# A gated four-layer decoder: routing of the third mixture made during the second, router weights spread from bf16 parts, GpSimd's key splitting placed after the routers

## The diff under test

1. In the third mixture the routing leaves its beginning. VectorE computes the weights in the second mixture ahead of expert 2; TensorE turns them after the up product of expert 3 and spreads them in two steps after those of experts 4 and 5, in ring banks of their own order; ScalarE copies them to a table of its own (`weights_of_layer_2`). The third mixture's up products follow its logits directly.
2. In every one of the three, the float32 weight is split by VectorE into three bf16 parts (three more instructions beside the first copy). TensorE turns the parts as bf16 and spreads them by a bf16 product over 24 rows with a 0/1 matrix `pick`. The first two mixtures still turn the float32 weights too, for the bias product.
3. GpSimd's `split_keys` waits for the weights of the first and second mixture, and in the third for the last hidden chunk of expert 0.

```diff
+def early_units(e):
+    return {1: [("parts2", "dve")], 2: [("spread2.0", "act"), ("spread2.1", "act")],
+            3: [("spread2.2", "act"), ("spread2.3", "act")]}.get(e, [])
...
 def unit_order():
...
                 U += up_units(L, n) if n < E else []
+                if L == 1:
+                    U += early_units(e)
...
 # TensorE
+    def turn_parts(out):
+        for b in range(NB):
+            op = pe.transpose(out[:, b * S:(b + 1) * S], M.weight_parts[:, b, :, :].rearrange("p n e -> p (n e)"), M.ident16[0:S, 0:S])
+        return op
+    def spread_pair(out, n):
+        for j in range(2):
+            e = 2 * n + j
+            op = pe.matmul(out[:, j * NT:(j + 1) * NT], M.pick[:, e:e + 1].broadcast_to([WEIGHT_PARTS * E, 128]), M.partsT[:, :],
+                           start=True, stop=True)
+        return op
     def spread_weights(L):
         pe.wait_ge(M.weight_ready.sem, M.weight_ready.at(L))
+        turn_parts(M.wide[0:WEIGHT_PARTS * E, 0, 0:NT // 2].bitcast(BF16)).then_inc(M.parts_filled.sem, M.parts_filled.one(L))
         for b in range(NB):
-            op = pe.transpose(M.wide[0:E, 0, b * S:(b + 1) * S], M.weight[:, b, :], ident[0:S, 0:S])
+            op = pe.transpose(M.wide[0:E, 1, b * S:(b + 1) * S], M.weight[:, b, :], ident[0:S, 0:S])
         op.then_inc(M.weightT_filled.sem, M.weightT_filled.one(L))
-        pe.wait_ge(M.weightT_kept.sem, M.weightT_kept.at(L))
+        pe.wait_ge(M.parts_kept.sem, M.parts_kept.at(L))
         for n in range(E // 2):
+            if n == 1:
+                pe.wait_ge(M.weightT_kept.sem, M.weightT_kept.at(L))
             if n >= 2:
                 pe.wait_ge(M.spread_kept.sem, M.spread_kept.at((L, n - 2)))
-            for j in range(2):
-                e = 2 * n + j
-                op = pe.matmul(M.wide[:, (n + 1) % 2, j * NT:(j + 1) * NT], ident[0:E, e:e + 1].broadcast_to([E, 128]),
-                               M.weightT[:, :], start=True, stop=True)
-            op.then_inc(M.spread_filled.sem, M.spread_filled.one((L, n)))
+            spread_pair(M.wide[:, n % 2, :], n).then_inc(M.spread_filled.sem, M.spread_filled.one((L, n)))
         pe.wait_ge(M.spread_kept.sem, M.spread_kept.at((L, E // 2 - 1)))
+    def early_weights(e):
+        for name, _ in early_units(e):
+            if name == "parts2":
+                pe.wait_ge(M.weight_ready.sem, M.weight_ready.at(2))
+                free(name)
+                op = turn_parts(bank(M, name)[0:WEIGHT_PARTS * E, 0:NT // 2].bitcast(BF16))
+            else:
+                empty("parts2")
+                free(name)
+                op = spread_pair(bank(M, name), int(name.split(".")[1]))
+            op.then_inc(M.filled.sem, M.filled.one(name))
...
         logits(L)
-        if L == 2:
-            spread_weights(L)
...
                 up(L, e + 2)
+            if L == 1:
+                early_weights(e)
...
 # ScalarE
-        if L == 2:
-            keep_spread(L)
...
+            if L == 1 and e >= 2:
+                keep_early(e - 2)
...
 # VectorE
-            dve.tensor_scalar(M.weight[:, :, :], first, tanh, None, ALU.mult)\
-                .then_inc(M.weight_ready.sem, M.weight_ready.one(L))
+            then(dve.tensor_scalar(M.weight[:, :, :], first, tanh, None, ALU.mult))
+            split_weights(L)
+    def split_weights(L):
+        high, middle, low = [M.weight_parts[:, :, n, :] for n in range(WEIGHT_PARTS)]
+        rest = M.weight_rest[:, :, :]
+        then(dve.tensor_copy(high, M.weight[:, :, :]))
+        then(dve.tensor_tensor(rest, M.weight[:, :, :], high, ALU.subtract))
+        then(dve.tensor_copy(middle, rest))
+        dve.tensor_tensor(low, rest, middle, ALU.subtract).then_inc(M.weight_ready.sem, M.weight_ready.one(L))
...
     def mixture(L):
-        route(L)
-        keep_weightT(L)
+        if L < 2:
+            route(L)
+            keep_weightT(L)
         for e in range(E):
+            if L == 1 and e == 2:
+                dve.wait_ge(M.spread_kept.sem, M.spread_kept.at((1, E // 2 - 1)))
+                route(2)
+            if L == 1 and e == 3:
+                keep_early_parts()
...
 # GpSimd
         pool.wait_ge(M.emptied["act"].sem, M.emptied["act"].at(last))
+        if L < 3:
+            pool.wait_ge(M.weight_ready.sem, M.weight_ready.at(L - 1))
+        else:
+            pool.wait_ge(M.hidden_ready.sem, M.hidden_ready.at((2, 0, 3)))
         then(pool.tensor_copy(M.kparts[:, 0, :, :], M.kT))
         then(pool.tensor_tensor(M.kT, M.kT, M.kparts[:, 0, :, :], ALU.subtract))
         then(pool.tensor_copy(M.kparts[:, 1, :, :], M.kT))
         pool.tensor_tensor(M.kparts[:, 2, :, :], M.kT, M.kparts[:, 1, :, :], ALU.subtract)\
             .then_inc(M.k_parts.sem, M.k_parts.one(str(L)))
```

More of the change, by code:

```diff
@@ L52 @@
 PARTS = 3
+WEIGHT_PARTS = 3
 Q_PART = (0, 0, 0, 1, 1, 1, 2, 2)
@@ L186, in small_loads @@
             ("gate_b", [S, 2, E], f, True), ("b2", [E, 2, D], f, False),
+            ("pick", [WEIGHT_PARTS * E, E], f, False),
             ("up_bias0", [128, 2, E, 4], f, False), ("up_bias1", [128, 1, E, 4], f, False),
@@ L308, in place @@
     M.weightT = sb("weightT", [E, NT])
+    M.weight_rest = sb("weight_rest", [S, NB, E])
+    M.weight_parts = sb("weight_parts", [S, NB, WEIGHT_PARTS, E], BF16)
+    M.partsT = sb("weight_parts_turned", [WEIGHT_PARTS * E, NT], BF16)
+    M.pick = sb("pick16", [WEIGHT_PARTS * E, E], BF16)
+    own = sb("weights_of_layer_2", [128, E * NT])
+    M.weight_wides = [M.weight_wide, M.weight_wide, own[:, :].rearrange("p (e t) -> p e t", e=E)]
     M.r_logits, M.r_equal, M.r_first, M.r_second, M.r_place = [
@@ L371, in place @@
     M.weight_ready = steps("weight_ready", [0, 1, 2])
-    M.weightT_filled = steps("weightT_filled", [0, 1, 2])
-    M.weightT_kept = steps("weightT_kept", [0, 1, 2])
-    pairs = [(L, n) for L in range(3) for n in range(E // 2)]
+    M.parts_filled = steps("parts_filled", [0, 1])
+    M.parts_kept = steps("parts_kept", [0, 1])
+    M.weightT_filled = steps("weightT_filled", [0, 1])
+    M.weightT_kept = steps("weightT_kept", [0, 1])
+    pairs = [(L, n) for L in range(2) for n in range(E // 2)]
     M.spread_filled = steps("spread_filled", pairs)
@@ L1093, in route, with keep_early @@
         act.activation(v, M.r_rows[:, 1, :] if L == 0 else v, ACT.Exp).then_inc(M.exp_routed.sem, M.exp_routed.one(L))
+    def keep_early(e):
+        for name, who in early_units(e):
+            if who == "act":
+                n = int(name.split(".")[1])
+                keep(name, M.weight_wides[2][:, 2 * n:2 * n + 2, :], bank(M, name)[:, 0:2 * NT].rearrange("p (e t) -> p e t", e=2))
     def keep_spread(L):
@@ L1098, in keep_spread @@
             act.activation(M.weight_wide[:, 2 * n:2 * n + 2, :],
-                           M.wide[:, (n + 1) % 2, 0:2 * NT].rearrange("p (e t) -> p e t", e=2), ACT.Copy)\
+                           M.wide[:, n % 2, 0:2 * NT].rearrange("p (e t) -> p e t", e=2), ACT.Copy)\
                 .then_inc(M.spread_kept.sem, M.spread_kept.one((L, n)))
@@ L1544, in route, with keep_early_parts @@
             then(dve.tensor_tensor(first, first, second, ALU.add))
-            dve.tensor_scalar(M.weight[:, :, :], first, tanh, None, ALU.mult)\
-                .then_inc(M.weight_ready.sem, M.weight_ready.one(L))
+            then(dve.tensor_scalar(M.weight[:, :, :], first, tanh, None, ALU.mult))
[7 more added lines that the diff above has]
+        dve.tensor_tensor(low, rest, middle, ALU.subtract).then_inc(M.weight_ready.sem, M.weight_ready.one(L))
     def keep_weightT(L):
+        dve.wait_ge(M.parts_filled.sem, M.parts_filled.at(L))
+        dve.tensor_copy(M.partsT[:, :], M.wide[0:WEIGHT_PARTS * E, 0, 0:NT // 2].bitcast(BF16))\
+            .then_inc(M.parts_kept.sem, M.parts_kept.one(L))
         dve.wait_ge(M.weightT_filled.sem, M.weightT_filled.at(L))
-        dve.tensor_copy(M.weightT[:, :], M.wide[0:E, 0, 0:NT]).then_inc(M.weightT_kept.sem, M.weightT_kept.one(L))
+        dve.tensor_copy(M.weightT[:, :], M.wide[0:E, 1, 0:NT]).then_inc(M.weightT_kept.sem, M.weightT_kept.one(L))
+    def keep_early_parts():
+        filled("parts2")
+        dve.tensor_copy(M.partsT[:, :], bank(M, "parts2")[0:WEIGHT_PARTS * E, 0:NT // 2].bitcast(BF16))\
+            .then_inc(done.sem, done.one("parts2"))
     def mixture(L):
-        route(L)
-        keep_weightT(L)
+        if L < 2:
+            route(L)
+            keep_weightT(L)
         for e in range(E):
+            if L == 1 and e == 2:
[3 more added lines that the diff above has]
+                keep_early_parts()
             if e >= 2:
@@ L1559, in mixture @@
             if e % 2 == 0:
-                dve.wait_ge(M.spread_kept.sem, M.spread_kept.at((L, e // 2)))
+                if L < 2:
+                    dve.wait_ge(M.spread_kept.sem, M.spread_kept.at((L, e // 2)))
+                else:
+                    dve.wait_ge(M.emptied["act"].sem, M.emptied["act"].at(f"spread2.{e // 2}"))
```

(8 more changed lines are left out.)

## The computation

```python
x = x + tanh(g_xattn[0]) * L0_xattn(layernorm(x), ctx, ...)
x = x + tanh(g_ffn[0])   * L0_ffn(layernorm(x), ...)   # 8 experts, top 2 of the logits, silu
x = x + tanh(g_xattn[1]) * L1_xattn(layernorm(x), ctx, ctx, ...)
x = x + tanh(g_ffn[1])   * L1_ffn(layernorm(x), ...)   # 8 experts, top 2 of the softmax, relu
x = x + tanh(g_xattn[2]) * L2_xattn(...)
x = x + tanh(g_ffn[2])   * L2_ffn(layernorm(x), expert_indices, expert_weights, w1, w2, bias)
x = x + tanh(g_xattn[3]) * L3_xattn(...)
x = x + tanh(g_ffn[3])   * L3_ffn(...)                 # top 1 with capacity

def _L2_ffn_ref(x, scores, expert_weights, expert_indices, w1, w2, bias):
    ...
    flat_idx = expert_indices.reshape(-1)
    flat_w = expert_weights.reshape(-1)
    order = jnp.argsort(flat_idx)
    ...
    h = gelu(ragged_dot(xs, w1, tokens_per_expert))
    ys = ragged_dot(h, w2, tokens_per_expert)
    ys = ys * flat_w[order][:, None]
```

## The kernel as it stood

| | before |
|---|---|
| runs | 573.46 and 590.57 us, median 582.01 us |
| the profiled execution, its own time | 574.21 us |
| its span, slowest core / fastest core | 572.0 / 565.3 us |
| busy, share of the span | PE 88%, VectorE (DVE) 49%, ScalarE (ACT) 38%, GpSimd (POOL) 11% |
| chain that ended last | PE 74%, DVE 11%, ACT 7%, DMA 3% |
| mean granted TensorE clock, of full speed | 0.937 |
| 104 to 122 us: PE, DVE, POOL busy, clock | 13.50, 10.26, 8.68 us, 0.79 |
| 250 to 268 us: the same | 13.42, 9.97, 8.62 us, 0.81 |
| 371 to 388 us: the same | 7.46, 7.84, 9.88 us, 0.58 |

### Profiler output for the unedited kernel

How to read it: one execution, slowest core, us unless ns; L and a number is a source line. 1 busy time by engine, 2 the same in 40 slices (tenths; PEclk the granted TensorE clock), 3 DMA queues, 4 the chain that set the end, 5 groups by cost and what they waited for, 6 DMA issues and landing times.

```text
span 572.0 us, 9845 instructions; the slowest of 8 cores (565.3 to 572.0 us)
## 1 busy us (share of the span) xinstructions
PE 502.7 (88%) x3896; PEld 437.9 (77%) x3896; DVE 282.2 (49%) x666; ACT 218.8 (38%) x577; POOL 62.1 (11%) x49
## 2 busy tenths in 40 slices
PE   3999999889999987878999789849999999896695
PEld 3887777679999876767999667639999998775442
DVE  3667864543433678744123787452212214776521
ACT  4521655131222288832231376522112122774221
POOL 0400000600000093341000000060000000000000
PEclk9999999869999979977899799958999999999699
DMA  6630206832569930000479994000335999905171
GB/s 169 215 93 2 93 1 202 264 121 111 220 148 117 224 126 1 3 1 0 148 177 116 205 356 184 2 0 1 148 147 201 179 122 334 330 2 165 57 275 37
DMA packets 17717, 75.71 MB, mean 132 GB/s; under 512 B 3808, under 2 KB 11213, under 8 KB 12808
## 3 DMA queue, kind: packets, MB, share of 16 engines
q1 hardware_dynamic: 17672, 75.08, 48.2%
HBM read 66.00 MB, written 0.20 MB: 116 GB/s over the span
## 4 chain that ended last, share of the span: by engine, by line
PE 74%; DVE 11%; ACT 7%; DMA 3%; issue 3%; SPq 0%; DVEq 0%
PE ring L556 35%; PE wide L833 16%; PE ring L571 8%; PE wide L694 4%; PE wide L816 3%; DMA first_matrices<-in_experts 2%; PE wide L720 2%; ACT weights L1035 2%; PE wide L713 2%; PE ring L661 2%; DVE negmax L1303 1%; DVE queries_or_hidden L1311 1%; DVE route_equal L1498 1%; DMA first_matrices<-in_wk 1%; ACT scores_kept L1020 1%
## 5 line engine op out<-in xcount | busy, mean ns | idle before, releaser
L1571 DVE TENSOR_TENSOR queries_or_hidden<-query_parts_or_active,attended_or_weights 128x400 f32<-128x400 f32 x48 | 27.5, 575 | 101.1 <-ACT query_parts_or_active L1126 66.8
L571 PE MATMUL ring<-ident,weights 100*121 100x100 f32 x384 | 65.7, 287 | 11.9 <-ACT weights L1035 10.2
L556 PE MATMUL ring<-xnT,first_matrices 128*128 128x200 f32 x352 | 69.8, 362 | 1.9 <-ACT attended_or_weights L1098 1.2
L556 PEld LDWEIGHTS ring<-xnT,first_matrices 128*128 128x128 f32 x352 | 67.5, 211 | 3.1 <-ACT attended_or_weights L1098 2.3
L571 PEld LDWEIGHTS ring<-ident,weights 100*121 100x121 f32 x384 | 52.3, 189 | 22.2 <-ACT weights L1035 17.7
L556 PE MATMUL ring<-xnT,expert_slots 128*128 128x200 f32 x320 | 56.1, 333 | 0.0
L1303 DVE TENSOR_REDUCE negmax<-ring 100x1 f32<-100x361 f32 x96 | 49.5, 525 | 11.7 <-PE ring L556 11.4
L556 PEld LDWEIGHTS ring<-xnT,expert_slots 128*128 128x128 f32 x320 | 54.6, 190 | 0.0
L1311 DVE COPY queries_or_hidden<-ring 121x300 f32<-121x300 f32 x104 | 47.6, 463 | 12.6 <-PE ring L571 11.9
L1035 ACT ACTIVATE weights<-scores_kept,negmax 100x361 f32<-100x361 f32 x64 | 37.8, 592 | 29.1 <-DVE negmax L1300 29.1
L833 PE MATMUL wide<-queries_or_hidden,first_matrices 128*128 128x200 f32 x256 | 48.2, 346 | 0.0
(11 more groups left out here) (207 smaller groups left out, 774.9 us busy)
## 6 DMA issues: line engine op xcount, KB each, us to landing
first_matrices<-in_experts SPq DMA_DIRECT2D x8, 2048.0 KB, 20.3
expert_slots<-in_experts SPq DMA_DIRECT2D x6, 2048.0 KB, 22.8
keys<-weights SPq DMA_DIRECT2D x48, 180.5 KB, 16.9
first_matrices<-in_experts SPq DMA_DIRECT2D x4, 1536.0 KB, 7.8
expert_slots<-in_experts SPq DMA_DIRECT2D x4, 1536.0 KB, 12.2
first_matrices<-in_experts SPq DMA_DIRECT2D x4, 1024.0 KB, 15.6
expert_slots<-in_experts SPq DMA_DIRECT2D x4, 1024.0 KB, 14.3
matrices<-in_matrices SPq DMA_DIRECT2D x3, 1280.0 KB, 17.4
```

Source lines behind the costliest of these rows:

```text
L556: op = pe.matmul(o, l, r, start=first, stop=last)
L571: op = pe.transpose(o, i, ident[0:rows, 0:rows])
L1571: dve.tensor_tensor(M.hidden[:, e % 2, 2 * u:2 * u + 2, :], a.rearrange("p (j t) -> p j t", j=2), M.weight_wide[:, e:e + 1, :].broadcast_t ...
```

## Measured

The edit saved 3.9% of the run time.

| | before | after |
|---|---|---|
| fastest execution | 573.46 us | 552.4 us |
| median of all executions | 578.0 us (10) | 554.28 us (11) |
| ratio, after to before | | 0.9606, 95% interval 0.9572 to 0.9641 |
| profiled execution, slowest core's span | 572.0 us | 551.2 us |
| mean granted TensorE clock, that core | 0.937 | 0.951 |

The change made the kernel 3.9% faster. Single executions scatter upward when one die is disturbed, and the ratios leave those out. By the ratio, the profiled 574.2 us of before become 551.6.

What follows compares the result with a forecast made beforehand. The prediction took TensorE to bound the kernel, waiting for router weights at each mixture's head. Savings of 13.8 + 4.5 + 3.3 = 21.6 us off the profiled 574.2 gave 552.5 us, range 545 to 562.

Steps and rivals of the forecast that it cites:

- 13.8 in the third mixture: Head of the third mixture: without routing, turning and spreading, the first up product follows the normed input at once, 13.8 us saved.
- 4.5 in the first: First mixture: about 1.0 us of TensorE idling, 2.8 of turning and spreading, 0.7 for the earlier norm, 4.5 us saved.
- 3.3 in the second: Second mixture: 4.3 us saved on the same stretch, less about 1 us for the third's turning and spreading.
- a forecast of 3.2: First mixture: turning and spreading, 6.0 us before, estimated at 3.2 us, with the four copies setting the pace.
- the wait for weights and the slow norm: First mixture: TensorE's 1.05 us idling for the weights should go, about 1.0 us, and the norm come 0.7 us earlier.
- I expect no lasting change from the granted clock: Heads of the mixtures: short gaps remain there, so no lasting clock change was expected and no time counted for it.
- the 4.3 forecast: Second mixture: 4.3 us saved on the same stretch as in the first, before the third's added turning and spreading.
- The way to the other side: All three mixtures: key splitting, about 9 us each, holds VectorE's hidden-layer products and TensorE waits: 27 us back, 579 us.

## Review

### Why the prediction was right, and where it was off

The prediction was 552.5 us, from 574.2 less 13.8 in the third mixture, 4.5 in the first and 3.3 in the second (the sum gives 552.6). The fastest execution took 552.4 and the median was 554.28, in the range of 545 to 562.

**Main cause.** The third mixture no longer makes, turns and spreads its router weights at its head. TensorE's first up product started 13.8 us after the normed input was ready and now starts after 0.10 us; the stage shrank from 103.6 to 89.05 us, median of the cores. With the early routing alone (float32 spreading in the first two mixtures and GpSimd's early splitting as before) it took 89.9 us, so this part by itself brings 13.7 of the 14.55 us, and the kernel took 563.8 us where the kernel before took 575.59 on the same chip. The predicted term of 13.8 us was right. Where the other 0.85 us come from is not shown: 89.05 is the middle between four cores at 88.2 us and four at 89.9, and the early routing alone had two and six.

**GpSimd's hold was real but not the main cause.** Before, a comparison of 16 elements took 2.58 us beside GpSimd's splitting; with the splitting behind the router it takes 0.18. Added alone to the kernel before, GpSimd's wait gave 0.980 of the time (interval 0.967 to 0.993), and with it taken out the changed kernel stood at 0.972 instead of 0.961. In the third mixture the wait alone brought back only 4.15 us. As whole kernels the two parts are closer than the stages suggest: the early routing alone also gave 0.980 (fastest execution against fastest), since it loses 1.7 us in the second mixture. Each of the two kernels also lost 1.5 or 1.6 us in the last attention. The hold is also a part of what the early routing removes, so in the third mixture the 4.15 us and the 13.7 do not add up. The Trainium skill, page "SBUF — State Buffer", section "SBUF: two separate sides", calls the pair of ports that VectorE and GpSimd share an exclusive lock: whichever starts first, a VectorE instruction with two SBUF inputs or a GpSimd instruction that reads SBUF, has it for its whole length. The trace agrees: in the changed kernel a VectorE product of two SBUF inputs that began at 116.81 us took 3.04 us and ended 0.2 us after GpSimd's instruction (116.71 + 2.92 = 119.63), and with the splitting early, comparisons with two SBUF inputs waited likewise.

**The first mixture was mis-sized: 4.5 us forecast, 6.45 measured.** The terms that it named were right: turning and spreading took 2.87 us for a forecast of 3.2, and the wait for weights and the slow norm are gone. The step that failed is "I expect no lasting change from the granted clock". At the start of the first mixture TensorE idles for the norm, 2.25 us with GpSimd splitting and 1.52 us without. After 2.25 us, 32 up products took 7.34 us or more on all 8 cores of before; after 1.52 us they took 5.66 us on 6 of 8 cores of the changed kernel, so 1.7 us more was gained there: those six took 73.0 to 73.1 us for the stage and the other two, still at 7.34, 74.8 us, which is 4.8 us less than before and close to the forecast. With GpSimd's wait taken out of the changed kernel, 7 of 8 cores were back at 7.34 or more, and the stage at 78.6 us. That the wait for GpSimd brings this is shown; that it does so through the length of the gap is argued from these counts.

**The bf16 spreading** shortened the first mixture: with float32 spreading put back in the first two mixtures, that stage took 2.9 us more. But that kernel as a whole took 0.965 of the time before (interval 0.960 to 0.970) against 0.961 (0.957 to 0.964), so what bf16 is worth to the whole time is not shown.

**The second mixture: 3.3 us forecast, 2.7 measured.** Its head shrank by 4.1 us of the 4.3 forecast, although TensorE now waits 1.04 us for a hidden product that GpSimd holds. The mis-sized term is the added turning and spreading for the third mixture: 1.7 us by the timelines instead of about 1, and the kernel with the early routing alone lost the same 1.7 us there.

**The last attention lost 1.65 us, which was not forecast.** It took 48.6 us on all cores before and 50.1 to 50.3 on 6 of 8 after. On these 6 cores eight projection products take 3.48 to 3.66 us, on the other two 1.97:

```profile
503.76 3.48 PE L731 MATMUL wide<-matrices,attended_or_weights 128*100 128x256 f32 x8 [0.70 <-DVE attended_or_weights L1391]
```

```profile
496.45 1.97 PE L731 MATMUL wide<-matrices,attended_or_weights 128*100 128x256 f32 x8 [0.70 <-DVE attended_or_weights L1391]
```

The idling ahead is the same 0.70 us; the granted clock was 0.76 and 0.99 in these stretches. With float32 spreading in the first two mixtures, 6 of 8 cores stayed at 48.6 or 48.7. With the early routing alone, with GpSimd's wait alone and with the wait taken out, 7, 6 and 7 of 8 cores took 49.9 us or more. What decides it is open. That the time came out so near the forecast is luck in part, as misses on both sides nearly cancelled: 1.95 us more gained than forecast in the first mixture and 0.75 in the third, 0.6 less in the second and 1.65 lost here.

**The way to the other side** was that the moved splitting holds VectorE's hidden products and TensorE waits for all of it, 27 us. VectorE was held, 7.92 us for three products in the third mixture, but on the slowest core TensorE waited in one place, in the second mixture, 1.04 us, since one or two experts' up products stood between.

### What to carry to other kernels

Work that depends on inputs alone, here a routing given from outside, belongs where the engines idle, not at the head of the stage that uses it: the saving was the whole chain of VectorE, TensorE and ScalarE, 13.7 us, not the 6 us of TensorE's products in it, for 1.7 us where the work was moved to. Where a tiny VectorE instruction takes as long as a GpSimd instruction beside it, move the GpSimd work behind the short chain that TensorE waits for, and check that the VectorE work it holds instead has an expert's worth of matrix products as cover. Ask of a shorter idle gap ahead of a long run of products also what the clock may give: with 0.73 us less idling, 6 of 8 cores gained 1.7 us more here. It pays only where nothing else is late. On the one core that had quick up products without GpSimd's wait, TensorE then stood 3.57 us for the weights. And test two parts alone as well as together: each of these two gave 2% by itself, and they share a part of the third mixture's gain.

### What the runs showed of the hardware that was not expected

Whether an idle gap costs the clock was not settled by its length alone. With GpSimd's wait in place and the same 1.52 us of idling, 32 up products took 5.66 us on 6 of 8 cores of the changed kernel, on 8 of 8 with float32 spreading, and on 3 of 8 with the wait alone (7.22 to 8.33 us on the rest). With 2.25 us of idling it was no core of before, none of the early routing alone, and 1 of 8 of the changed kernel without the wait. At the start of the second mixture the difference is smaller: with 2.21 us of idling 1, 3 and 2 of 8 cores of those three kernels had the 5.66 us, and with 1.65 us 3, 6 and 5 of 8 of the changed kernel, of that with float32 spreading and of that with the wait alone.

The hold goes both ways: while VectorE's 128x400 products ran, GpSimd's float32 subtraction took 3.13 us instead of 2.92, and its cast 1.62 instead of 1.39:

```profile
376.76 3.13 POOL L1811 TENSOR_TENSOR scores_kept<-scores_kept,weights 128x1444 f32<-128x1444 f32 x1
...
379.95 1.62 POOL L1812 CAST weights<-scores_kept 128x1444 bf16<-128x1444 f32 x1
```
